# Attention block: the last head projected undivided, chunk 0's mask in VectorE's reduction, third parts inside the loop, six heads' sums per bank

## The diff under test

- Sums of six heads share a bank (groups of 6, 6 and 4 heads; in the last chunk 6, 6, 3 and 1), so that copies, additions, turns and reciprocals go by groups, 13 instead of 24.
- The last head of the last chunk is neither turned nor divided ahead of the projection. Its sums are multiplied by the last 8 rows of the output weights, laid out in a zeroed tile, with one column more that brings out the denominator; VectorE divides in the residual. The other fifteen heads are turned in the loop's slot NT - 1 and projected right after the loop.
- The last unit's four diagonal blocks are masked one by one.
- In chunk 0 VectorE adds the mask in its reduction, as in the later chunks, and TensorE's mask matmul goes.
- Second and third parts of chunk 1: ScalarE's half moves behind a copy, VectorE's subtractions move into slots 1 and 5. ScalarE's queue issues two of the first chunk's transfers of third key parts.
- In the last chunk's norms the mean is subtracted directly, without the shift; GpSimd norms the first half and adds its bias, VectorE does the second half's.
- The eight warming matmul rounds were seven, and ScalarE's copy of maxima stands last in its slot.

```diff
+    GROUPS = [(c, h, k) for c in range(NC) for h, k in ([(0, 6), (6, 6), (12, 4)] if c < NC - 1 else [(0, 6), (6, 6), (12, 3), (15, 1)])]
+    SUBTRACT_AT = {1: 2, 5: 3}
...
@@ sync
-            direct_k(2)
-            sp.dma_start(k_dram[0, :, 2, :, :].rearrange("d h t -> h d t"), k_parts[:, 0, 2, :]).then_inc(last_parts_stored, 16)
@@ scalar
+            act.wait_ge(third_part, 2)
+            act.dma_start(*direct_k_rows(0, 2)).then_inc(rows_direct, 16)
+            act.dma_start(k_dram[0, :, 2, :, :].rearrange("d h t -> h d t"), k_parts[:, 0, 2, :]).then_inc(last_parts_stored, 16)
             copy_whole(4)
-            take_second(2)
-            take_second(3)
             copy_whole(5)
             copy_whole(6)
             copy_whole(7)
             copy_values(0)
+            take_second(2)
+            take_second(3)
...
@@ gpsimd
+            def mask_last_unit():
+                for r in range(BC):
+                    g = NT - BC + r
+                    d = probs[:, g % P_RING * CW + r * BT:g % P_RING * CW + (r + 1) * BT]
+                    pool.wait_ge(t_exped, g + 1)
+                    pool.affine_select(out=d, in_=d, compare_op=ALU.is_ge, fill=0.0, base=0,
+                                       pattern=[[1, BT]], channel_multiplier=-1).then_inc(masked, 1)
...
@@ tensor: max_tile
-                                   keys, start=True, stop=c > 0)
-                if c == 0:
-                    for m in range(0, BT, COL):
-                        mm = pe.matmul(s_bank[i % S_RING][m:m + COL, w - BT:w], ident_b[:, m:m + COL], mask[:, CW - BT:],
-                                       start=False, stop=True)
+                                   keys, start=True, stop=True)
...
+            def turn_others():
+                pe.wait_ge(heads_scaled, LAST)
+                pe.wait_ge(s_reduced, REDUCED[NT - 1])
+                for b in range(BC):
+                    for m in range(0, BT, COL):
+                        mm = pe.matmul(s_bank[0][m:m + COL, b * BT:(b + 1) * BT], heads_q[:, (NC - 1) % 2, b, m:m + COL],
+                                       ident_f[:], start=True, stop=True)
...
+            def attend_others():
+                pe.wait_ge(heads_copied, 2 * HALVES + 1)
+                for b in range(BC):
+                    for m in range(0, BT, COL):
+                        i = queries(b, m)
+                        mm = pe.matmul(s_bank[1][m:m + COL, b * BT:(b + 1) * BT], heads_t[0:OTHERS, (NC - 1) % 2, i:i + COL],
+                                       wout_sb[0:OTHERS, :], start=True, stop=True)
...
+            def attend_last(a):
+                if a == 0:
+                    pe.wait_ge(sums_copied, 2 * LAST + 1)
+                    pe.wait_ge(last_weights_loaded, 16 * BC)
+                else:
+                    pe.wait_ge(sums_copied, 2 * LAST + 2)
+                for t in range(2):
+                    b = 2 * a + t
+                    to = s_bank[2 + a][:, t * (E + 1):(t + 1) * (E + 1)]
+                    for m in range(0, BT, COL):
+                        mm = pe.matmul(to[m:m + COL], sums[:, LAST % 2, m:m + COL], w_last[:, b, :], start=True, stop=b < BC - 1)
...
-            pe.wait_ge(heads_scaled, len(TRIPLETS))
-            pe.wait_ge(s_reduced, REDUCED[NT - 1])
-            turn_heads_half(0)
-            turn_heads_half(1)
-            attend_half(0)
-            attend_half(1)
+                if g == TURN_OTHERS_AT:
+                    turn_others()
+            attend_others()
+            attend_last(0)
+            attend_last(1)
...
@@ vector: reduce_diagonal
-                if c == 0:
-                    dve.tensor_reduce(tile_max[:, u % M_RING, r, c:c + 1], s_bank[i % S_RING][:, 0:w], AX.X,
-                                      ALU.max).then_inc(s_reduced, 1)
-                    return
-                dve.wait_ge(s_reduced, REDUCED[i - 2])
+                if i >= 2:
+                    dve.wait_ge(s_reduced, REDUCED[i - 2])
                 dve.tensor_tensor_reduce(masked_scores[:, r % 2, 0:w], s_bank[i % S_RING][:, 0:w], mask[:, CW - w:], 1.0,
                                          -3.0e38, ALU.add, ALU.max, tile_max[:, u % M_RING, r, c:c + 1]).then_inc(s_reduced, 1)
...
@@ vector: residual_half
+                dve.reciprocal(inv, projected[:, :, E]).then_inc(last_inverted, 1)
+                dve.wait_ge(last_inverted, a + 1)
+                for t in range(2):
+                    ins = dve.scalar_tensor_tensor(out=half(z, a)[:, t, :], in0=projected[:, t, 0:E], scalar=inv[:, t:t + 1],
+                                                   in1=half(z, a)[:, t, :], op0=ALU.mult, op1=ALU.add)
...
             for a in range(2):
-                scale_shift(a, 0, z_dev, z_inverted, z_shift)
-                round_half(a)
-            for a in range(2):
-                norm_half(a, 0, z, y, y_ready)
+                invert_deviation(a, 0, z_dev, z_inverted)
+                norm_half(a, 0, z, y8, y_rounded)
+            norm_half(1, 0, z, y, y_ready)
```

More of the change, by code:

```diff
@@ L50, in postln_block_kernel @@
     UNIT_OF = [u for u in range(NU) for _ in range(SIZE[u])]
-    TRIPLETS = [(c, t) for c in range(NC) for t in range(6)]
-    LAST_UNIT = [c * H + min(3 * t + 2, H - 1) for c, t in TRIPLETS]
+    GROUPS = [(c, h, k) for c in range(NC) for h, k in ([(0, 6), (6, 6), (12, 4)] if c < NC - 1 else [(0, 6), (6, 6), (12, 3), (15, 1)])]
+    LAST_UNIT = [c * H + h + k - 1 for c, h, k in GROUPS]
+    GROUP_OF = [n for n, (c, h, k) in enumerate(GROUPS) for _ in range(k)]
+    MORE = 2 * BT
     LAG = 6
@@ L100, in postln_block_kernel @@
     COPY_SUMS_AT = {g + 1: n for n, g in enumerate(SUMS_AT)}
[L101 to L104, removed]
+    LAST = len(GROUPS) - 1
+    ADD_MORE_AT = {g + 2: n for n, g in enumerate(SUMS_AT[:LAST])}
+    TURN_SUMS_AT = {g + 4: n for n, g in enumerate(SUMS_AT[:LAST])}
+    INVERT_AT = {g + 5: n for n, g in enumerate(SUMS_AT[:LAST])}
+    SCALE_AT = {g + 7: n for n, g in enumerate(SUMS_AT[:LAST])}
+    TURN_OTHERS_AT = NT - 1
+    OTHERS = E - D
     EARLY = 4
@@ L113, in postln_block_kernel @@
     X_AT = {first + 4 * b: c * BC + b for c, first in enumerate((46, 150, 330, 500)) for b in range(BC)}
+    SUBTRACT_AT = {1: 2, 5: 3}
     PARTS_AT = {70: 4, 86: 5, 130: 6, 146: 7}
-    TURN_HEADS_AT = {SUMS_AT[6 * c + 5] + 11 + 3 * a: 2 * c + a for c in range(NC - 1) for a in range(2)}
-    AFTER = [SUMS_AT[6 * c + 5] + 16 for c in range(NC - 1)]
+    LAST_WEIGHTS_AT = F[3 * H + 8]
+    assert LAST_WEIGHTS_AT > max(PARTS_AT) + 10
+    TURN_HEADS_AT = {SUMS_AT[3 * c + 2] + 11 + 3 * a: 2 * c + a for c in range(NC - 1) for a in range(2)}
+    AFTER = [SUMS_AT[3 * c + 2] + 16 for c in range(NC - 1)]
     ATTEND_AT = {g + 1 + 2 * a: 2 * c + a for c, g in enumerate(AFTER) for a in range(2)}
@@ L155, in postln_block_kernel @@
     FIRST_VALUES_AT = {}
-    for n, (c, t) in enumerate(TRIPLETS):
-        u = c * H + 3 * t
+    for n, (c, h, k) in enumerate(GROUPS):
+        u = c * H + h
         FIRST_VALUES_AT[F[u] + LAG if c else VALUES_END[u] - DIAGONAL + 1] = n
@@ L215, in postln_block_kernel @@
         probs = sb("probs", [BT, (P_RING + 1) * CW])
[L216 to L219, removed]
+        sums = sb("sums", [BT, 2, 2 * BT])
+        more_sums = sb("more_sums", [BT, 2, 2 * BT])
+        turned = sb("turned", [BT, 2, 2 * BT])
+        inverse = sb("inverse", [BT, 2, 2, BC, 3])
         heads_q = sb("heads_q", [BT, 2, BC, E])
@@ L241, in postln_block_kernel @@
         rstd = sb("rstd", [BT, 2, NB])
-        shift = sb("shift", [BT, 2, NB])
+        last_inverse = sb("last_inverse", [BT, BC])
         eps = sb("eps", [BT, 1])
@@ L326, in postln_block_kernel @@
         last_parts_stored = sem("last_parts_stored")
+        last_weights_preset = sem("last_weights_preset")
+        last_weights_loaded = sem("last_weights_loaded")
+        others_ready = sem("others_ready")
+        last_projected = sem("last_projected")
+        last_inverted = sem("last_inverted")
+        first_normed = sem("first_normed")
+        last_biased = sem("last_biased")
         weights_ready = sem("weights_ready")
@@ L357, in postln_block_kernel, with triplets @@
         LAST_BLOCK = slice(BT - VW, BT)
+        def triplets(n):
+            c, h, k = GROUPS[n]
+            return [(a, h + 3 * a, min(3, k - 3 * a)) for a in range((k + 2) // 3)]
         def used_bank(n):
@@ L471, in _ @@
                     store_out(STORE_AT[g])
+                if g == LAST_WEIGHTS_AT + 40:
+                    sp.wait_ge(last_weights_preset, BC + 1)
+                    for q in range(BC):
+                        sp.dma_start(w_last[q * VW:q * VW + D, q, 0:E], woutT[OTHERS:E, :]).then_inc(last_weights_loaded, 16)
             for a in range(2):
@@ L524, in _, with preset_last_weights @@
             pool.wait_ge(constants, 7)
+            def preset_last_weights():
+                pool.wait_ge(third_part, 2 * NC)
+                pool.memset(w_last, 0.0).then_inc(last_weights_preset, 1)
```

(127 more changed lines are left out.)

56 lines of the change are left out of this document (20 added, 36 removed).

## What the kernel has to compute

```python
Q = (hidden_states @ Wq.T).reshape(b, t, h, d)
latent_k = hidden_states @ Wk_down.T
latent_v = hidden_states @ Wv_down.T
q_lat = jnp.einsum('bthd,hdl->bthl', Q, q_to_latent)
logits = jnp.einsum('bthl,bsl->bhts', q_lat, latent_k) / math.sqrt(l)
logits = jnp.where(causal[None, None], logits, jnp.float32(-1e+30))
attn = jax.nn.softmax(logits, axis=-1)
ctx_lat = jnp.einsum('bhts,bsl->bhtl', attn, latent_v)
heads = jnp.einsum('bhtl,hld->bthd', ctx_lat, v_up)
out = heads.reshape(b, t, h * d) @ Wout.T
...
x = _layernorm(x + out)
y = quantize_e4m3(x) @ quantize_e4m3(weight).T + bias
x = _layernorm(x + y)
```

## The kernel as it stood

| | before |
|---|---|
| median of 3 runs | 454.29 us (453.44 to 455.5) |
| profiled execution | 453.82 us, span 452.0 us |
| PE busy | 424.4 us (94%) |
| DVE busy | 383.3 us (85%) |
| ACT busy | 384.7 us (85%) |
| POOL busy | 188.6 us (42%) |
| chain that ended last | PE 63%, DVE 13%, ACT 11%, issue 5%, POOL 3% |

### Its profile

One profiled execution on the slowest core, in us unless ns is written; L12 is line 12 of the kernel. 1 busy time (PEld: TensorE's weight loads), 2 busy tenths in 40 slices (PEclk: granted clock), 3 DMA queues, 4 the chain that ended last, 5 costly groups with the idle time before them and its releaser, 6 DMA issues.

```text
span 452.0 us, 24986 instructions
## 1 busy us (share of the span) xinstructions
PE 424.4 (94%) x10620; PEld 280.1 (62%) x10620; DVE 383.3 (85%) x865; ACT 384.7 (85%) x806; POOL 188.6 (42%) x533
## 2 busy tenths in 40 slices
PE   8899999999989899999999999999999999999971
PEld 4566656665656576666666675676666667767540
DVE  4798899898989989989898999899899999988017
ACT  3689988898989789898989897899989999999952
POOL 6666657758873322833531312126426112122011
PEclk9999999999999999999999999999999999999995
DMA  4554431302231200200202001000201000000000
GB/s 134 126 148 140 99 89 57 83 14 67 65 76 56 66 3 5 55 3 25 70 4 67 4 3 55 5 3 4 57 3 39 15 4 4 4 4 3 3 4 24
DMA packets 13167, 19.06 MB, mean 42 GB/s; under 512 B 2044, under 2 KB 9588, under 8 KB 13056
## 3 DMA queue, kind: packets, MB, share of 16 engines
q1 hardware_dynamic: 12408, 16.60, 14.0%
q0 software_dynamic: 416, 0.70, 0.7%
q10 hardware_dynamic: 232, 0.16, 0.1%
HBM read 11.63 MB, written 4.19 MB: 35 GB/s over the span
## 4 chain that ended last, share of the span: by engine, by line
PE 63%; DVE 13%; ACT 11%; issue 5%; POOL 3%; DMA 2%; SPq 1%; ACTq 0%; DVEq 0%; POOLq 0%
PE t_bank L891 20%; PE t_bank L898 19%; PE s_all L872 19%; ACT probs L733 9%; DVE tile_max L1145 7%; ACT q_aug L746 2%; DVE masked_scores L1158 2%; PE t_bank L950 1%; DMA k_parts_dram<-k_parts 1%; PE t_bank L838 1%; DMA q2l_sb<-in_q2lT 1%; PE s_all L876 1%; PE t_bank L970 1%; PE t_bank L959 1%; DMA k_aug<-k_parts_dram 1%
## 5 line engine op out<-in xcount | busy, mean ns | idle before, releaser
L733 ACT ACTIVATE probs<-t_bank 128x512 f32<-128x512 f32 (+3 forms) x640 | 315.6, 537 | 41.4 <-PE t_bank L891 27.8
L891 PE MATMUL t_bank<-q_aug,k_aug 99*32 99x512 bf16 (+3 forms) x2560 | 244.3, 350 | 3.0 <-ACT q_aug L746 0.8
L1145 DVE TENSOR_REDUCE tile_max<-s_all 128x2 f32<-128x1024 f32 x192 | 229.2, 1216 | 19.0 <-PE s_all L872 16.7
L872 PE MATMUL s_all<-k_aug,q_aug 72*32 72x512 bf16 (+3 forms) x2560 | 238.2, 349 | 5.0 <-DVE tile_max L1145 3.5
L898 PE MATMUL t_bank<-probs,v_head 128*32 128x128 f32 x4352 | 234.6, 272 | 3.8 <-POOL probs L553 3.2
L898 PEld LDWEIGHTS t_bank<-probs,v_head 128*32 128x32 f32 x4352 | 143.1, 110 | 64.7 <-issue 5.8
L872 PEld LDWEIGHTS s_all<-k_aug,q_aug 72*32 72x32 bf16 x2560 | 75.3, 96 | 40.9 <-DVE tile_max L1145 29.6
L1158 DVE CUSTOM_DVE_ANT_0 masked_scores<-s_all,mask 128x128 bf16<-128x128 f32 x192 | 85.5, 482 | 9.6 <-PE s_all L872 2.2
L891 PEld LDWEIGHTS t_bank<-q_aug,k_aug 99*32 99x32 bf16 x2560 | 75.7, 94 | 28.2 <-ACT q_aug L746 9.6
L553 POOL TENSOR_SCALAR_AFFINE_SELECT probs<-probs 128x512 f32<-128x512 f32 x64 | 40.8, 638 | 38.5 <-ACT probs L733 22.4
L541 POOL CAST max_parts<-neg_max 128x4 bf16<-128x4 f32 x63 | 12.2, 194 | 99.6 <-DVE neg_max L1164 99.3
(11 more groups left out here) (128 smaller groups left out, 240.7 us busy)
## 6 DMA issues: line engine op xcount, KB each, us to landing
q_aug<-q_parts_dram SPq DMA_DIRECT2D x14, 288.0 KB
k_aug<-k_parts_dram SPq DMA_DIRECT2D x42, 96.0 KB
k_aug<-k_aug SPq DMA_DIRECT2D x12, 108.0 KB
q_parts_dram<-q_parts SPq DMA_DIRECT2D x10, 128.0 KB, 2.5
k_parts_dram<-k_parts SPq DMA_DIRECT2D x10, 128.0 KB, 3.2
xT_sb<-in_xT SPq DMA_DIRECT2D x4, 256.0 KB, 3.5
x_sb<-in_x SPq DMA_DIRECT2D x16, 64.0 KB, 3.0
out<-z SPq DMA_DIRECT2D x3, 256.0 KB, 2.5
```

The lines of the kernel that those rows point to most:

```text
L733: act.activation(probs[:, p + o:p + CW], used_bank(BANK_T[g])[:, o:CW], ACT.Exp).then_inc(t_exped, 1)
L872: mm = pe.matmul(s_bank[i % S_RING][m:m + COL, 0:w], q_aug[0:ROWS, u % Q_RING, r * BT + m:r * BT + m + COL], keys, start=True, stop=c > 0)
L891: mm = pe.matmul(bank[m:m + COL, o:CW], k_aug[0:MAXED, j // BC, h, j % BC * BT + m:j % BC * BT + m + COL], q_aug[0:MAXED, u % Q_RING, o:CW ...
L1145: dve.tensor_reduce(tile_max[:, u % M_RING, r:r + 2, cc], scores, AX.X, ALU.max).then_inc(s_reduced, 1)
```

## Expected

TensorE was taken to set the pace over most of the run, its matmuls unchanged, so time was sought at the two ends: 454.3 - 4.4 (tail) + 1.0 (chunk 0) - 0.5 (startup) - 1.0 (copies) = 449.4 us, range 446.5 to 451.9.

## Timing with the edit

New time over old: 0.9866, so faster.

| | before | after |
|---|---|---|
| median | 454.85 us (453.44 to 455.5, 4 runs) | 447.83 us (447.15 to 448.39, 4 runs) |
| ratio | | 0.9866, 95% interval 0.9839 to 0.9892 |
| profiled execution | 453.82 us, span 452.0 us | 447.7 us, span 446.0 us |

A forecast was written before the change was run, and what follows sets the result against it.

The forecast's parts named there:

- The tail: From the last exponential to the end, all serial: residual starts 3.7 us earlier, 0.3 given back, another 1.0 gained; minus 4.4 us.
- a mask of 0.25, a last value piece of 0.2: Behind the last exponential, followed by the others' projection (1.1) and half a projection (0.6): residual starts near 436.2 us.
- The turn of the other fifteen heads: Moved ahead of the loop's end; the estimate of what is left after the last exponential gives it no time.
- reciprocals and multiply-adds: In the tail: the reciprocals and two multiply-adds per half give back 0.3 us of the earlier residual.
- The split of the bias: In the tail: bias (0.91 us) split between GpSimd and VectorE, together with dropped shift steps (0.17 each), saves another 1.0 us.
- The copies of sums: Eleven fewer copies of sums are worth about 1.0 us.
- Start and chunk 0: Chunk 0: plus 1.0 us net from VectorE's mask, accumulator reads and moved subtractions; startup: minus 0.5 from earlier third parts.
- The feared side: Chunk 0 wholly VectorE-bound, 5.3 and 1.4 us in full, tail's gain kept to 4: 457.0 us; slower by over 0.5%: 0.04.

## Review

### Why the prediction was right in the sum, and not in its terms

The kernel was forecast at 449.4 us within 446.5 to 451.9, from 454.3, and took 447.83. The direction, the range and the place of the largest gain were right. The sum came close because two terms were wrong in opposite directions, 1.2 us too much in the tail and 1.7 too little in the loop; that is luck in part.

**The main cause: two gains, tail and copies.** The kernel's 640 tiles are counted from 0; tile 63 is the last of the first chunk of queries, and the loop is what lies between its exponential and the last one. With the tail's changes alone, and everything ahead of it as in the kernel before, the stretch from the last exponential to the end shrank from 18.4 to 15.2 us. With the sums of six heads per bank added to that, the loop shrank from 372.06 to 369.40 us, and the time was 447.7 us, the same as with the whole change. So these two account for the whole result. The profiles split it into 3.2 us for the tail and 2.7 for the sums; the times split it otherwise, into 4.3 (453.68 to 449.38 us with the tail alone) and 1.7, and why they differ stays open. Warming round, third parts, VectorE's mask and the place of the copy of maxima are not needed for the result, since 447.7 us comes without them. That each is worth nothing is not shown: with seven warming rounds the changed kernel took 449.83 us.

**The tail was forecast at minus 4.4 us and gave minus 3.2 in the profiles.** That it is one serial chain, and that turn, division and a second turn of the last head need not stand in it, was right. The step that failed is the account of what is left behind the last exponential: "a mask of 0.25, a last value piece of 0.2" and then the projections. (Its four pieces add up to 2.15 us, while the residual's start at 436.2 allows 2.6.) The turn of the other fifteen heads was taken as free because it moves into the loop, but TensorE was the engine that set the pace in the loop's last slots. The turn takes 0.87 us there, directly in the chain, and 1.09 us of value matmuls queued up behind it, of which only the last piece had to wait for the last mask (done at 431.09); the values were finished at 432.30, 1.65 us behind the last exponential, where 0.45 was forecast. No run moves the turn elsewhere; its price is read from the chain. Then the addition of the residual to the fifteen heads' projection (0.70 us) and the reciprocal (0.18 us) stand in the chain too, and the addition was missing from the sum. The divided residual began 3.5 us behind the last exponential's end (430.65 to 434.15) instead of the forecast 2.6; before, the residual began 6.27 us behind it.

From there to the end the change was forecast to save 0.7 us net (1.0 less the 0.3 of reciprocals and multiply-adds) and saved 0.37 (12.12 us before, 11.75 after). All of it came behind the second residual's start (6.56 us before, 5.93 after); up to there the new kernel took longer, 5.82 us instead of 5.56. The split of the bias gained nothing on the way: GpSimd normed its half first and ended its bias at 439.90, VectorE's two additions took 1.03 us and ended at about 440.0, and the second residual waited for both, while the linear layer's result was ready at 439.47.

```profile
438.99 0.91 POOL L664 TENSOR_TENSOR y<-y,bias_sb 128x128 f32<-128x128 f32 x2
439.02 1.03 DVE L1371 TENSOR_TENSOR y<-y,bias_sb 128x128 f32<-128x128 f32 x2
439.09 0.38 ACT L846 ACTIVATE f_h<-s_all 128x256 f16<-128x256 f32 x1
...
439.97 0.41 DVE L1325 TENSOR_TENSOR y<-y,f_h 128x256 f32<-128x256 f32 x1
```

**The copies of sums were forecast at minus 1.0 us and the loop gave minus 2.7.** The prediction began from TensorE setting the pace over most of the run and priced eleven fewer copies without a working; these are eleven pairs of copies. The term was named, the size was off. In the stretch from 62 to 425 us ScalarE's copies took 5.0 and 4.8 us before and 3.4 and 3.3 after. First the kernel before, then after (count, then busy us and mean ns):

```profile
L742 ACT ACTIVATE sums<-t_bank 128x128 f32<-128x128 f32 x18 | 5.0, 278 | 0.4
L741 ACT ACTIVATE more_sums<-t_bank 32x128 f32<-32x128 f32 x18 | 4.8, 265 | 0.4
```

```profile
L802 ACT ACTIVATE sums<-t_bank 128x256 f32<-128x256 f32 x9 | 3.4, 378 | 0.0
L803 ACT ACTIVATE more_sums<-t_bank 32x256 f32<-32x256 f32 x9 | 3.3, 371 | 0.2
```

That is 3.1 us less work on ScalarE and 2.7 us less loop. ScalarE is busy for only 85% of the span, but the copies come where a unit ends, and there the exponentials follow each other without a pause: in the last chunk an exponential that had two copies ahead of it started 0.59 us later, and 0.45 us of that stayed. With sums of three heads put back into the changed kernel, the time rose to 450.56 us (ratio 0.9924, interval 0.9896 to 0.9952). That the sums per bank shorten the loop is shown by these runs; that it is ScalarE's copies, and not the additions and turns that fell away with them, is read from the traces.

**Start and chunk 0 were forecast at plus 0.5 us net; the times show nothing, the profiles rather a loss.** The whole change reached the end of tile 63 at 61.64 us, the kernel before at 61.82 in one profile and 60.85 in another; the first of these had a late start, with the full clock on record only from 8.86 us. The feared side, that chunk 0 is wholly bound by VectorE so that 5.3 us of accumulator reads and 1.4 us of subtractions come in full, did not come to that: VectorE rose from 13.94 to 14.43 of 15 us between 20 and 35 us, and from tile 3 to tile 15 the change took 10.6 us where the kernel before took 8.9. What the profiles show beside it is the clock. Without the mask's matmuls the granted clock fell from 1.00 to 0.5 between 24 and 26 us. With TensorE's mask put back into the changed kernel the clock stayed at 1.00 and tile 15 ended 1.0 us earlier, yet only 0.46 us of that was left at tile 63, nothing at the end of the loop, and the kernel took 448.38 us, not told apart from 447.83.

Whether the start's part of the change costs something stays open: the profile of the tail and the groups alone reached tile 63 at 60.01 us, 1.6 earlier than the whole change, but both take the same time within their scatter, and single profiles differ by 1 us there on their own.

### What to carry to other kernels

Work that moves from the tail into the loop is free only if its engine has idle time in the very slots where it lands; here TensorE had none, and 0.87 us stood in the chain. Price small operations at the places where they stand: an engine with 15% idle time overall had none at the end of a unit, and with 3.1 us of copying saved there the loop became 2.7 us shorter. Before reading a difference of 1 us at the start out of two profiles, take a second profile of one of them. And see that the parts of a gain add up in the times as well as in the profiles; here they do so only in their sum.

### What the runs showed of the hardware

- The first matmuls vary from execution to execution: in two profiles of the kernel before the first projection took 1.93 and 1.07 us. The views give a granted clock of 1.00 for both, but the trace's record of the clock begins only with its rise to the full level, at 8.86 us in the first and at 4.23 in the second; what lies ahead of the record is shown as 1.00. The single matmul records say the same: 128x512 f32 took 1.06 us each ahead of the rise and 0.59 to 0.62 behind it, near the ratio of the two clock levels, 1.2 and 2.4 GHz. In the eight profiles the rise lay between 3.72 and 8.86 us, with seven rounds of warming (3.90 to 8.86) as with eight (3.72 to 5.75). The Trainium skill ("TensorE: Matmul & The Clock Gate", Part 1: The HAM clock gate) says that the clock starts low, is released by activity, and that how many matmuls run slowly varies from run to run; the two profiles agree in their durations.
- Taking work off TensorE can lower its clock: in all three profiles without chunk 0's mask matmuls the granted clock fell to 0.50, at 20.8 to 22.8 us, and in none of the five with them. Ahead of the fall, between 16 and 20 us, TensorE was busy for 2.0 to 2.4 of 4 us with 56 to 64 matmuls in these three, and for 2.4 to 3.3 us with 76 to 124 in the five. In the kernel before TensorE was busy for 1.03 of 2.00 us between 20 and 22, and the clock stayed at 1.00.
- VectorE's additions of two tensors take longer beside GpSimd's. In the kernel before, the same addition of 128x256 took 0.66 us while GpSimd added the bias and 0.41 us after GpSimd had ended; the second profile gives the same two figures:

```profile
444.50 1.91 POOL L617 TENSOR_TENSOR y<-y,bias_sb 128x128 f32<-128x128 f32 x4 [8.12 <-DVE y L1245]
445.43 0.66 DVE L1252 TENSOR_TENSOR y<-y,f_h 128x256 f32<-128x256 f32 x1 [0.36 <-POOL y L617]
446.75 0.41 DVE L1252 TENSOR_TENSOR y<-y,f_h 128x256 f32<-128x256 f32 x1
```

  In the kernel after, VectorE's two bias additions of 128x128 took 1.03 us beside GpSimd's two (0.91), and right behind them VectorE added 128x256, as many elements, in 0.41 us. The Trainium skill ("SBUF — State Buffer", SBUF: two separate sides) says that a VectorE operation with two inputs in SBUF and a GpSimd operation that reads SBUF exclude each other for a whole instruction; these durations agree.
